# Units of blocks 0, 1-2, 3-4, 5-6 and 7 in an interaction-network kernel, the first one alone spread by matmuls

## The chip, the cores and the metric

One Trainium2 chip, eight cores. Each core takes 64 of the 512 samples and runs the same program on them; no data goes between cores. The time is that of the slowest core, in microseconds on the device. The trace is one execution taken by the hardware profiler. TensorE's clock has two levels, 2.4 GHz (granted clock 1.00) and 1.2 GHz (0.50).

## The reference

39 embedding rows of 16 numbers per sample, three layers of pairwise interaction, each summed over the 16 numbers, then three dense layers:

```python
e = jnp.stack([tbl_f[ids[:, f]] for f in range(39)], axis=1)          # 512 x 39 x 16
def _cin_layer(X0, Xi, W, b):                                          # W: 128 x (39 * Fi)
    return jnp.einsum('hjk,bjd,bkd->bhd', W.reshape(128, 39, Fi), X0, Xi) + b[None, :, None]
Xi, res = e, []
for W, b in ((W0, b0), (W1, b1), (W2, b2)):
    Xi = _cin_layer(e, Xi, W, b)
    res.append(Xi.sum(axis=2))
h = jnp.concatenate(res + [dense_ctx], axis=1)
h = relu(h @ W_top1 + b_top1); h = relu(h @ W_top2 + b_top2); y = h @ W_top3
```

(The loop over the tables is shortened here.)

## The kernel before

A core's 64 samples are eight **blocks** of 8 samples, 128 columns (sample, number) each. The order of work is written out by hand: every engine runs a loop over blocks q = 0 to 7 and **groups** g = 0 to 9 (a group is four of the 39 fields, the last one three), and tables named `..._AT` say after which (q, g) an engine does something else.

**Layer 0** works on **units** of blocks: 0, 1, 2-3, 4-5, 6-7 (`UNITS`). It needs the rows of a unit in two forms on 117 partitions: `common`, each field three times, and `shifted`, seven tiles of the fields turned against each other. VectorE multiplies the two into `products_all` (lines 458 and 473), and TensorE multiplies seven tiles by `w_sb` into `quad_ps` (`layer0`, line 663). The result x1 is kept whole (`x_first`) and split into a high and a low part (`x_hi`, `x_lo`).

The forms come in two ways. Units 0 and 1 (one block each): three gathers by POOL (line 291), masks on VectorE (445), six spreading matmul records on TensorE (613), a split (830, 450), one matmul for `common` (625) and seven turning ones (629), a transpose (639). Units 2 to 4 (two blocks each): five gathers of 128 rows (298); SP then writes the rows to memory in three transfers (379) and reads them back as `common` (389) and `shifted` (394); transposes by `select` (651). The unit by matmuls runs within block 0: spread behind group 1, turned behind group 3, transposed behind group 6, layer 0 behind group 7.

**Layer 1** (`layer1`, line 682): per block and group one matmul of 128 columns against four fields of w1. Block 0, and groups 6 to 9 of block 1, multiply the whole 32-bit values (two records each); all others make three passes over split values, high by high, high by low, low by high. w1 is loaded in five parts (`W1_PARTS`: groups 0; 1-2; 3-5; 6-7; 8-9) on SP's queue (362) and split by ScalarE (814) and VectorE (438). Block 0's groups wait for the part they are in. The results of groups 2, 4, 7 and 9 are scaled and added by VectorE out of two PSUM banks (526), those of the others are scaled by ScalarE out of three banks (858) and added by POOL (315); VectorE reduces a block (535).

**Layer 2** folds x2 into g (722), which is split and multiplied by w2 at the end (781); w2 comes in five parts over w1's place (371) and is split on the way. The dense layers' weights go over `shifted` (427) when the last units' products are made; the dense layers follow (755 to 806).

SP issues its transfers in program order and waits in between: the first picks, constants, w0, second picks; after the second gather of unit 0 has landed, the bias row and parts 0 and 1 of w1; after the third gather part 2; after part 1 has landed part 3; after part 2 part 4; then unit 2's and unit 3's rows; four parts of w2; unit 4's rows; the rest.

Of the kernel before, what the change touches and what calls it, by code (L numbers as in the profile page):

```python
# [7 lines left out]
F32 = mybir.dt.float32  # L8
# [19 lines left out]
UNITS = ((0, 1), (1, 2), (2, 4), (4, 6), (6, 8))  # L28
FIRST_PAIR = 2
PAIRS = len(UNITS) - FIRST_PAIR  # L30
# [52 lines left out]
WHOLE_FROM = 6  # L83
# [17 lines left out]
ROWS_AT = {(2, 8): 3, (4, 2): 4}  # L101
# [11 lines left out]
BIAS_Z1_AT = (6, 0)  # L113

PART_STARTS = {0: (0, TILES_A), 1: (0, TILES_A),
               **{u: tuple(t0 for key in sorted(PRODUCTS_AT) for unit, t0, _ in PRODUCTS_AT[key] if unit == u)
                  for u in range(FIRST_PAIR, len(UNITS))}}
# [4 lines left out]
GATHER_AT = {(0, -1): ((3, 0), (3, 1), (3, 2)), (0, 0): ((3, 3), (3, 4)), (1, 0): ((4, 0),), (1, 1): ((4, 1),),  # L122
             (1, 2): ((4, 2),), (1, 3): ((4, 3), (4, 4))}
# [3 lines left out]
BATCH_END, BATCH_STARTS = (0, 1, 3, 3, 5, 5, 7, 7), (0, 1, 2, 4, 6)  # L127
# [31 lines left out]
def build(nc, picks0, picks1, tables, x_pairs, w0, w1, w2, consts_in, b1_row, ctx_in, wt1, wt1c, wt2,  # L159
          out):  # L160
    with ExitStack() as stack:
# [34 lines left out]
        shifted_of = {}
        for unit in range(FIRST_PAIR, len(UNITS)):
            half = QT * PC * ((unit + 1) % 2)
            shifted_of[unit] = shifted[0:PK, half:half + QT * PC].rearrange("p (t c) -> p t c", t=QT)
# [33 lines left out]
        rows_ps = common_ps[0:PK, 256:256 + PC]  # L233
# [18 lines left out]
        one_gathered = [[sem(f"one_gathered{u}_{g}") for g in range(GATHERS0)] for u in range(FIRST_PAIR)]  # L252
        pair_gathered = [sem(f"pair_gathered{u}") for u in range(PAIRS)]
# [756 lines left out]
```

## Time and profile before

| | |
|---|---|
| median of the runs | 122.39 us (119.5, 122.39, 122.61) |
| the profiled run | 116.87 us, its slowest core's span 114.8 us |
| spans of the eight cores | 112.5 to 114.8 us |
| busy TensorE, VectorE, ScalarE, POOL | 103.8, 74.9, 73.8, 78.9 us |
| moved by the load queues | 11.20 MB, 98 GB/s over the span |

The span runs from the first instruction of a core to its last. Times in rows are microseconds from the span's start. PE is TensorE, DVE VectorE, ACT ScalarE; SPq is SP's queue of transfers, and what stands there is the issue of a transfer, not its bytes.

### The profile page before, as it was taken

How to read it: one execution, taken by the hardware profiler on the slowest of the kernel's cores; microseconds unless marked ns; L12 is line 12 of the kernel's file. 1: busy time of each engine (PE TensorE's matmuls, PEld its weight loads, DVE VectorE, ACT ScalarE, POOL GpSimd, SP SyncE). 2: the span in 40 equal slices, each digit the busy share in tenths (PEclk: the TensorE clock that was granted, in tenths of full speed). 3: DMA queues.
4: the chain of work that ended last, by engine and by line, in shares of the span. 5: the costliest groups of instructions: out<-in, count | busy, mean ns of one | idle time of the engine just before them, and what ended most of it. 6: DMA issues, size and time to landing. Idle time of an engine off the chain costs nothing.

```text
span 114.8 us, 1624 instructions; the slowest of 8 cores (112.5 to 114.8 us)
## 1 busy us (share of the span) xinstructions
PE 103.8 (90%) x461; PEld 77.5 (68%) x461; DVE 74.9 (65%) x184; ACT 73.8 (64%) x248; POOL 78.9 (69%) x71
## 2 busy tenths in 40 slices
PE   0994989958998999998999999899999998999993
PEld 0424963632865766786888788688877776789991
DVE  2224423027999997999588769679899998960100
ACT  4101133328999846989759999986998999510051
POOL 1878788984774999899945977999998979000000
PEclk9999555799999999999999999999999999999998
DMA  2951596721841740794158200000291000000000
GB/s 26 195 168 14 126 380 194 233 21 6 220 133 45 168 138 0 210 388 153 11 115 286 95 6 0 3 0 0 93 423 46 6 0 0 0 0 0 0 0 0
DMA packets 7339, 11.20 MB, mean 98 GB/s; under 512 B 4311, under 2 KB 5188, under 8 KB 7331
## 3 DMA queue, kind: packets, MB, share of 16 engines
q1 hardware_dynamic: 6659, 10.95, 31.5%
q0 software_dynamic: 672, 0.16, 1.8%
q8 instruction: 3, 0.05, 0.2%
q14 instruction: 5, 0.04, 0.1%
HBM read 10.91 MB, written 0.19 MB: 97 GB/s over the span
## 4 chain that ended last, share of the span: by engine, by line
PE 54%; DVE 27%; issue 7%; DMA 5%; ACT 4%; SPq 1%; DVEq 0%
PE a_ps L682 15%; PE quad_ps L663 10%; PE d_ps L682 10%; DVE parts L526 8%; DVE w_lo L438 5%; DMA parts<-w_dram 5%; PE quad_ps L781 4%; DVE x2t L535 4%; DVE w_split L487 2%; PE g_bank L722 2%; ACT parts L858 2%; PE a_ps L712 2%; DVE left L526 2%; PE common_ps L629 1%; DVE products_all L473 1%
## 5 line engine op out<-in xcount | busy, mean ns | idle before, releaser
L858 ACT ACTIVATE parts<-a_ps,xt 128x128 f32<-128x128 f32 x160 | 44.7, 397 | 7.5 <-PE a_ps L682 3.8
L315 POOL TENSOR_TENSOR parts<-parts 128x512 f32<-128x512 f32 x23 | 29.6, 1287 | 10.4 <-ACT parts L858 8.7
L526 DVE SCALAR_TENSOR_TENSOR parts<-d_ps,xt,parts 128x128 f32<-128x128 f32 x88 | 25.2, 341 | 2.8 <-PE d_ps L682 2.6
L682 PE MATMUL a_ps<-w_hi,x_hi 128*128 128x512 f32 x40 | 18.6, 466 | 0.0
L298 POOL DMA_INDIRECT emb<-tables_dram,rows x15 | 15.8, 1050 | 3.4 <-issue 2.9
L663 PE MATMUL quad_ps<-products_all,w_sb 117*128 117x256 f32 (+1 forms) x70 | 17.1, 370 | 1.1 <-DVE products_all L473 0.9
L682 PE MATMUL a_ps<-w_lo,x_hi 128*128 128x512 f32 x40 | 15.9, 398 | 0.5 <-DVE w_lo L438 0.5
L663 PEld LDWEIGHTS quad_ps<-products_all,w_sb 117*128 117x128 f32 x70 | 12.6, 218 | 5.2 <-issue 3.9
L682 PE MATMUL a_ps<-w_hi,x_lo 128*128 128x512 f32 x40 | 15.8, 395 | 0.0
L315 POOL TENSOR_TENSOR left<-parts 128x512 f32<-128x512 f32 x8 | 11.9, 1485 | 1.0
L682 PE MATMUL d_ps<-w_hi,x_hi 128*128 128x512 f32 (+1 forms) x26 | 11.9, 457 | 0.1
L535 DVE TENSOR_REDUCE x2t<-left 128x128 f32<-128x1280 f32 x8 | 11.8, 1477 | 0.0
L858 ACT ACTIVATE left<-a_ps,xt 128x128 f32<-128x128 f32 x32 | 10.4, 518 | 0.8 <-PE a_ps L682 0.6
L682 PE MATMUL a_ps<-w_sb,x_first 128*128 128x512 f32 x16 | 9.7, 717 | 0.6 <-issue 0.6
L682 PE MATMUL d_ps<-w_hi,x_lo 128*128 128x512 f32 (+1 forms) x26 | 9.9, 382 | 0.0
L682 PE MATMUL d_ps<-w_lo,x_hi 128*128 128x512 f32 (+1 forms) x26 | 9.9, 381 | 0.0
L682 PEld LDWEIGHTS a_ps<-w_lo,x_hi 128*128 128x128 f32 x40 | 7.5, 189 | 2.5 <-DVE w_lo L438 0.9
L682 PEld LDWEIGHTS a_ps<-w_hi,x_hi 128*128 128x128 f32 x40 | 7.5, 188 | 2.2 <-issue 0.6
L682 PEld LDWEIGHTS a_ps<-w_hi,x_lo 128*128 128x128 f32 x40 | 7.5, 188 | 2.1 <-DVE x_lo L493 0.3
L605 PE MATMUL a_ps<-parts,no_bias 128*128 128x512 f32 x6 | 5.3, 1052 | 3.1 <-POOL rows L332 3.1
L322 POOL TENSOR_TENSOR diag<-xt,consts 128x312 f32<-128x312 f32 x8 | 7.7, 960 | 0.0
L291 POOL DMA_INDIRECT emb<-tables_dram,rows x6 | 6.5, 1076 | 1.5 <-issue 1.5
(111 smaller groups left out, 160.7 us busy)
## 6 DMA issues: line engine op xcount, KB each, us to landing
w_sb<-w_dram SPq DMA_DIRECT2D x6, 512.0 KB, 6.4
shifted<-x_pairs SPq DMA_DIRECT2D x3, 819.0 KB
parts<-w_dram SPq DMA_DIRECT2D x1, 896.0 KB
w_sb<-w_dram SPq DMA_DIRECT2D x2, 448.0 KB, 7.4
w_sb<-w_dram SPq DMA_DIRECT2D x1, 768.0 KB
shifted<-wt_dram SPq DMA_DIRECT2D x1, 768.0 KB, 5.4
shifted<-wt_dram SPq DMA_DIRECT2D x1, 512.0 KB, 7.0
common<-x_pairs SPq DMA_DIRECT2D x3, 117.0 KB
```

The costliest lines, as they stand in the source:

```text
L291: nc.gpsimd.indirect_dma_start(out=emb0[0:ROWS_G0, u, g, :], out_offset=None, in_=tables[:, :], in_offset=bass.IndirectOffsetOnAxis(ap=row ...
L298: nc.gpsimd.indirect_dma_start(out=emb1[0:rows, p, g, :], out_offset=None, in_=tables[:, :], in_offset=bass.IndirectOffsetOnAxis(ap=rows1[ ...
L315: nc.gpsimd.tensor_tensor(to, parts[:, q % 2, now, :], parts[:, q % 2, more, :], ALU.add).then_inc(pool_added, 1)
L322: nc.gpsimd.tensor_tensor(diag[:, q, :, 0:FIELDS], x, at, ALU.mult).then_inc(diag_ready, 1)
L438: nc.vector.tensor_tensor(w1_lo[:, j0:j1, :], w1_sb[:, j0:j1, :], w1_hi[:, j0:j1, :].bitcast(F32), ALU.subtract).then_inc(w1_lo_ready, 1)
L526: nc.vector.scalar_tensor_tensor(now, d_ps[n % D_RING][:, H * at:H * (at + 1)], xt[:, q, j:j + 1], before, ALU.mult, ALU.add).then_inc(vec ...
L535: nc.vector.tensor_reduce(x2t[:, q % 2, :], left[:, :, :], AX_X, ALU.add).then_inc(x2t_ready, 1)
L605: nc.tensor.matmul(a_ps[2][:, :], no_bias[:, :], warm_rows, start=True, stop=True)
L663: mm = nc.tensor.matmul(quad_ps[:, c0:c0 + wide], w0_sb[:, t, :], products_of(u)[:, t, :], start=(t == 0), stop=(t == QT - 1))
L682: return nc.tensor.matmul(bank[:, 0:H * len(fields)], x[:, 128 * q:128 * (q + 1)], w[:, fields[0]:fields[-1] + 1, :].rearrange("p j h -> p ...
L781: mm = nc.tensor.matmul(z3_split_ps, g_split[:, j, :, :].rearrange("p s b -> p (s b)"), w2_split[:, j, :, :].rearrange("p s h -> p (s h)") ...
L858: last = nc.scalar.activation(to, a_ps[n % A_RING][:, H * at:H * (at + 1)], ACT.Copy, scale=xt[:, q, j:j + 1])
```

## The change

Only block 0 is a unit by matmuls; blocks 1-2, 3-4, 5-6 and block 7 alone go through memory. Unit 1's five gathers follow unit 0's three on POOL; unit 2's come before block 0's adds, unit 4's three in block 3. On SP the second picks are loaded ahead of the constants; unit 1's rows are written between parts 1 and 2 of w1 and read back between parts 2 and 3; the waits between parts of w1 are gone; unit 2's rows follow part 4, the last unit's the last part of w2. VectorE multiplies unit 1 behind groups 2 and 4 of block 0, TensorE transposes blocks 1 and 2 and does four of its layer-0 tiles behind group 6 and three behind group 7; later units are done in blocks 2, 4 and 6. w1's parts are split at earlier places, and block 1's groups 6 and 7 make three passes like groups 0 to 5.

The core of the diff. Left out: the renaming of helpers that lose their unit argument, the removed calls for the old unit 1, and widths that are now read from `WIDE` and `HOME`.

```diff
-UNITS = ((0, 1), (1, 2), (2, 4), (4, 6), (6, 8))
-FIRST_PAIR = 2
-PAIRS = len(UNITS) - FIRST_PAIR
+UNITS = ((0, 1), (1, 3), (3, 5), (5, 7), (7, 8))
+LATER = range(1, len(UNITS))
...
+UNIT_B = [BLK_B * (b1 - b0) for b0, b1 in UNITS]
+WIDE = [D * rows for rows in UNIT_B]
+HOME = [256 * (u % 2) for u in range(len(UNITS))]
+FPG = [128 // rows for rows in UNIT_B]
+GATHERS = [-(-FIELDS // fields) for fields in FPG]
...
-WHOLE_FROM = 6
+WHOLE_FROM = 8
...
-SPREAD_AT, TURN_AT, XT_AT = (0, 1), (0, 3), (0, 6)
-TRANSPOSE_AT = {(1, 3): (2, 3), (2, 8): (4, 5), (4, 2): (6, 7)}
-L0_UNIT_AT = {(0, 7): 1}
-L0_TILES_AT = {(1, 6): (2, (0, 1)), (1, 7): (2, (2, 3, 4)), (1, 8): (2, (5, 6)),
-               **{(3, 1 + t): (3, (t,)) for t in range(QT)}, **{(5, 1 + t): (4, (t,)) for t in range(QT)}}
+TRANSPOSE_AT = {(0, 6): (1, 2), (1, 5): (3, 4), (3, 5): (5, 6), (5, 5): (7,)}
+L0_TILES_AT = {(0, 6): (1, (0, 1, 2, 3)), (0, 7): (1, (4, 5, 6)),
+               **{(2 * u - 2, 1 + t): (u, (t,)) for u in LATER[1:] for t in range(QT)}}
...
-HIGH_X0_AT, STORE_X0_AT = (0, 1), (0, 3)
-HIGH_W1_AT = {(0, 3): 1, (0, 7): 2, (1, 1): 3, (1, 5): 4}
-STORE_XT_AT = {(0, 7): (1,), (1, 3): (2, 3), (2, 8): (4, 5), (4, 2): (6, 7)}
-WHOLE_X1_AT = (0, 7)
-HIGH_X1_AT = {(1, 7): 2, (3, 7): 3, (5, 7): 4}
-ROWS_AT = {(2, 8): 3, (4, 2): 4}
+HIGH_W1_AT = {(0, 1): 1, (0, 5): 2, (0, 8): 3, (1, 1): 4}
+STORE_XT_AT = {(0, 7): (1, 2), (1, 5): (3, 4), (3, 5): (5, 6), (5, 5): (7,)}
+HIGH_X1_AT = {(0, 7): 1, (2, 7): 2, (4, 7): 3, (6, 7): 4}
+ROWS_AT = {(1, 5): 2, (3, 5): 3, (5, 5): 4}
...
-LOW_X0_AT, MULTIPLY_X0_AT = (0, 1), (0, 3)
-LOW_W1_AT = {(0, 4): 1, (0, 9): 2, (1, 9): 3, (2, 2): 4}
-SUM_X1_AT = (0, 7)
-LOW_X1_AT = {(1, 8): 2, (3, 7): 3, (5, 7): 4}
-PRODUCTS_AT = {(1, 2): ((2, 0, 4),), (1, 4): ((2, 4, QT),),
-               (2, 9): ((3, 0, 2),), (3, 0): ((3, 2, 3),), (3, 2): ((3, 3, 5),), (3, 4): ((3, 5, QT),),
-               (4, 9): ((4, 0, 2),), (5, 0): ((4, 2, 3),), (5, 2): ((4, 3, 5),), (5, 4): ((4, 5, QT),)}
+LOW_W1_AT = {(0, 2): 1, (0, 6): 2, (1, 1): 3, (1, 7): 4}
+LOW_X1_AT = {(0, 7): 1, (2, 7): 2, (4, 7): 3, (6, 7): 4}
+PRODUCTS_AT = {(0, 2): ((1, 0, 4),), (0, 4): ((1, 4, QT),),
+               (1, 9): ((2, 0, 2),), (2, 0): ((2, 2, 3),), (2, 2): ((2, 3, 5),), (2, 4): ((2, 5, QT),),
+               (3, 9): ((3, 0, 2),), (4, 0): ((3, 2, 3),), (4, 2): ((3, 3, 5),), (4, 4): ((3, 5, QT),),
+               (5, 9): ((4, 0, 4),), (6, 2): ((4, 4, QT),)}
...
-GATHER_AT = {(0, -1): ((3, 0), (3, 1), (3, 2)), (0, 0): ((3, 3), (3, 4)), (1, 0): ((4, 0),), (1, 1): ((4, 1),),
-             (1, 2): ((4, 2),), (1, 3): ((4, 3), (4, 4))}
+GATHER_AT = {(0, -1): ((2, 0), (2, 1), (2, 2)), (0, 0): ((2, 3), (2, 4)), (1, 0): ((3, 0),), (1, 1): ((3, 1),),
+             (1, 2): ((3, 2),), (1, 3): ((3, 3), (3, 4)), (3, 0): ((4, 0),), (3, 1): ((4, 1),), (3, 2): ((4, 2),)}
...
+            def load_unit(u):
                 sp.wait_ge(x_written[u], 48)
-                src = bass.AP(x_pairs.tensor, p * X_ROWS1 * PC, [[PC, FIELDS], [0, SPT], [1, PC]])
+                src = bass.AP(x_pairs.tensor, u * X_SIZE, [[WIDE[u], FIELDS], [0, SPT], [1, WIDE[u]]])
                 sp.dma_start(common[:, cols_of(u)], src).then_inc(common_loaded[u], 16)
-                if u == 4:
-
-                    sp.wait_ge(multiplied[2], 2)
-                src = bass.AP(x_pairs.tensor, p * X_ROWS1 * PC, [[PC, FIELDS], [QT * PC, SPT], [1, QT * PC]])
+                if u >= 3:
+
+                    sp.wait_ge(multiplied[u - 2], len(PART_STARTS[u - 2]))
...
             sp.dma_start(picks0_sb[:, :], picks0).then_inc(picks0_loaded, 16)
+            sp.dma_start(picks1_sb[:, :], picks1).then_inc(picks1_loaded, 16)
             sp.dma_start(consts[:, :], consts_in).then_inc(consts_loaded, 16)
             sp.dma_start(w0_both, w0).then_inc(w0_loaded, 16)
-            sp.dma_start(picks1_sb[:, :], picks1).then_inc(picks1_loaded, 16)
-
-            sp.wait_ge(one_gathered[0][1], 16)
+
+            sp.wait_ge(first_gathered[1], 16)
             sp.dma_start(b1_rows[:, :], b1_row.to_broadcast([128, H])).then_inc(b1_loaded, 16)
             load_w1(0)
             load_w1(1)
-            sp.wait_ge(one_gathered[0][2], 16)
+            write_unit(1)
             load_w1(2)
-            sp.wait_ge(w1_loaded[1], 16)
+            load_unit(1)
             load_w1(3)
-            sp.wait_ge(w1_loaded[2], 16)
             load_w1(4)
-            write_pair(2)
-            load_pair(2)
-            write_pair(3)
-            load_pair(3)
+            write_unit(2)
+            load_unit(2)
             load_w2(0)
             load_w2(1)
             load_w2(2)
             load_w2(3)
-            write_pair(4)
-            load_pair(4)
+            write_unit(3)
+            load_unit(3)
             load_w2(4)
-
-
-            sp.wait_ge(multiplied[3], 4)
-            sp.wait_ge(multiplied[4], 4)
+            write_unit(4)
+            load_unit(4)
+
+
+            for u in (3, 4):
+                sp.wait_ge(multiplied[u], len(PART_STARTS[u]))
...
                 if t0 == 0:
                     dve.wait_ge(shifted_loaded[u], 16)
-                    if u == FIRST_PAIR:
+                    if u == 1:
                         dve.wait_ge(common_loaded[u], 16)
                     else:
-                        dve.wait_ge(rows_copied, u - 2)
+                        dve.wait_ge(rows_copied, u - 1)
 
                         dve.wait_ge(l0_summed, u - 1)
-                wide = 128 * (UNITS[u][1] - UNITS[u][0])
-                rows = common[:, cols_of(u)] if u < 3 else rows_ps
+                rows = common[:, cols_of(u)] if u == 1 else rows_ps[:, 0:WIDE[u]]
...
-                    if (q, g) == SPREAD_AT:
-                        for gather in range(GATHERS0):
-                            spread_first(1, gather)
-                    if (q, g) == TURN_AT:
-                        turn_first(1)
-                    if (q, g) == XT_AT:
-                        transpose_first(1)
                     for ahead in TRANSPOSE_AT.get((q, g), ()):
                         transpose(ahead)
-                    if (q, g) in L0_UNIT_AT:
-                        layer0(L0_UNIT_AT[q, g], range(QT))
```

## Rows read from the trace of the kernel before

**Rows 1.** Busy time by stretch: stretch, length, engines, granted clock, DMA share, GB/s.

```profile
8.50:11.40 2.90, 1.28 (x10) 1.11 (x11) 1.48 (x5) 0.32 (x2) 2.49 (x3) 1.00 0.12 13
11.50:21.60 10.10, 9.41 (x32) 6.94 (x31) 2.83 (x7) 3.45 (x12) 8.02 (x10) 0.50 0.75 231
13.00:18.00 5.00, 4.45 (x16) 3.57 (x16) 0.81 (x4) 0.87 (x2) 3.87 (x4) 0.50 0.93 314
23.00:25.00 2.00, 0.82 (x6) 0.39 (x4) 0.30 (x1) 0.27 (x1) 1.57 (x3) 1.00 0.31 26
28.00:33.00 5.00, 4.62 (x23) 3.11 (x23) 5.00 (x13) 4.99 (x16) 3.45 (x3) 1.00 0.75 201
32.50:99.00 66.50, 64.71 (x277) 50.08 (x276) 58.59 (x145) 58.09 (x203) 55.62 (x43) 1.00 0.31 96
```

**Rows 2.** The chain that ended last, in order of time: start, length, what.

```profile
1.63 5.92 DMA parts<-w_dram
...
16.59 3.75 PE a_ps L682 x4
20.34 1.28 PE g_bank L613 x6
...
23.43 1.18 issue
...
39.25 0.87 PE quad_ps L663 x4
40.11 0.86 PE d_ps L682 x2
...
55.42 0.70 PE d_ps L682 x3
...
98.91 2.15 PE a_ps L712 x8
```

**Rows 3.** Timeline of TensorE: start, length, line, operation, idle before.

```profile
32.51 0.69 PE L682 MATMUL a_ps<-w_hi,x_hi 128*128 128x512 f32 x1
...
35.80 0.51 PE L682 MATMUL a_ps<-w_lo,x_hi 128*128 128x512 f32 x1 [0.49 <-DVE w_lo L438]
```

**Rows 4.** Timeline of SP's queue: issues of transfers.

```profile
2.10 0.42 SPq L399 DMA_DIRECT2D picks_sb<-picks_dram  x1
...
25.59 0.93 SPq L389 DMA_DIRECT2D common<-x_pairs  x1
26.57 0.78 SPq L394 DMA_DIRECT2D shifted<-x_pairs  x1
...
53.10 1.45 SPq L379 DMA_DIRECT2D x_pairs<-emb  x3
55.65 0.83 SPq L389 DMA_DIRECT2D common<-x_pairs  x1
...
79.55 0.34 SPq L427 DMA_DIRECT2D shifted<-ctx_in_dram  x1
```

**Rows 5.** The first line of the page.

```profile
span 114.8 us, 1624 instructions; the slowest of 8 cores (112.5 to 114.8 us)
```

**Rows 6.** Timeline of POOL and VectorE: the third and sixth gather, a mask's wait.

```profile
6.11 0.98 POOL L291 DMA_INDIRECT emb<-tables_dram,rows  x1 [0.27 <-issue]
...
10.21 0.98 POOL L291 DMA_INDIRECT emb<-tables_dram,rows  x1 [0.27 <-issue]
...
18.12 0.29 DVE L445 TENSOR_TENSOR parts<-emb,consts 104x128 f32<-104x128 f32 x1 [0.83 <-DMA emb<-tables_dram,rows]
```

**Rows 7.** Landings by tile: the gathered rows; the tile of the last weights.

```profile
DMA to landing us min/median/max: 1.6/3.2/5.5
...
DMA to landing us min/median/max: 3.4/4.7/7.0
```

**Rows 8.** Timeline of VectorE: unit 2's products.

```profile
36.69 1.64 DVE L473 TENSOR_TENSOR products_all<-shifted,common 117x1024 f32<-117x1024 f32 x1
...
39.29 2.02 DVE L473 TENSOR_TENSOR products_all<-shifted,common 117x768 f32<-117x768 f32 x1
```

More of the change, by code:

```diff
@@ L112 @@
 REDUCE_AT = {(1, 4): 0, (2, 4): 1, (3, 4): 2, (4, 4): 3, (5, 4): 4, (6, 4): 5, (7, 2): 6}
-BIAS_Z1_AT = (6, 0)
-PART_STARTS = {0: (0, TILES_A), 1: (0, TILES_A),
+BIAS_Z1_AT = (7, 0)
+PART_STARTS = {0: (0, TILES_A),
                **{u: tuple(t0 for key in sorted(PRODUCTS_AT) for unit, t0, _ in PRODUCTS_AT[key] if unit == u)
-                  for u in range(FIRST_PAIR, len(UNITS))}}
+                  for u in LATER}}
 LOW_G_AT = {(2, 5): 0, (3, 6): 1, (4, 5): 2, (5, 2): 3, (6, 2): 4, (7, 2): 5}
@@ L188, in build @@
         picks0_sb, picks1_sb = sb("picks0_sb", [ROWS_G0, PICKS0], I32), sb("picks1_sb", [128, PICKS1], I32)
-        rows0 = sb("rows0", [ROWS_G0, FIRST_PAIR, GATHERS0], I32)
-        rows1 = sb("rows1", [128, PAIRS, GATHERS1], I32)
+        rows0 = sb("rows0", [ROWS_G0, GATHERS0], I32)
+        rows1 = sb("rows1", [128, GATHER_OF[-1]], I32)
         passed = sb("passed", [128, 1], I32)
-        emb0 = sb("emb0", [ROWS_G0, FIRST_PAIR, GATHERS0, D])
-        emb1 = sb("emb1", [128, PAIRS, GATHERS1, D])
+        emb0 = sb("emb0", [ROWS_G0, GATHERS0, D])
+        emb1 = sb("emb1", [128, GATHER_OF[-1], D])
         shifted = sb("shifted", [128, QT * 512])
[L196 to L199, printed above, removed]
+        shifted_of = {unit: shifted[0:PK, QT * HOME[unit]:QT * (HOME[unit] + WIDE[unit])]
+                      .rearrange("p (t c) -> p t c", t=QT) for unit in LATER}
         common = sb("common", [PK, COLS])
@@ L377, in write @@
                 def write(row, g0, g1, rows):
-                    dst = bass.AP(x_pairs.tensor, (p * X_ROWS1 + row) * PC, [[D, rows], [FPG1 * PC, g1 - g0], [1, D]])
-                    sp.dma_start(dst, emb1[0:rows, p, g0:g1, :]).then_inc(x_written[u], 16)
-                write(0, 0, GATHERS1 - 1, 128)
-                write(FIELDS, 0, DUP_G1, 128)
-                write(FPG1 * (GATHERS1 - 1), GATHERS1 - 1, GATHERS1, LAST_G1)
-            def load_pair(u):
-                p = u - FIRST_PAIR
+                    dst = bass.AP(x_pairs.tensor, u * X_SIZE + row * WIDE[u],
+                                  [[D, rows], [FPG[u] * WIDE[u], g1 - g0], [1, D]])
@@ L387, in load_pair @@
+                    at = GATHER_OF[u]
+                    sp.dma_start(dst, emb1[0:rows, at + g0:at + g1, :]).then_inc(x_written[u], 16)
+                last = GATHERS[u] - 1
+                write(0, 0, last, 128)
+                write(FIELDS, 0, REPEATED[u], 128)
+                write(FPG[u] * last, last, last + 1, UNIT_B[u] * (FIELDS - FPG[u] * last))
+            def load_unit(u):
                 sp.wait_ge(x_written[u], 48)
-                src = bass.AP(x_pairs.tensor, p * X_ROWS1 * PC, [[PC, FIELDS], [0, SPT], [1, PC]])
+                src = bass.AP(x_pairs.tensor, u * X_SIZE, [[WIDE[u], FIELDS], [0, SPT], [1, WIDE[u]]])
@@ L489, in low_x1 @@
             def low_x1(u):
-                cols, c0 = cols_of(u), 128 * UNITS[u][0] % 512
-                wide = cols.stop - cols.start
+                cols, c0, wide = cols_of(u), HOME[u], WIDE[u]
                 dve.wait_ge(x1_hi_ready, u)
@@ L654, in layer0 @@
             def layer0(u, tiles):
-                c0, wide = 128 * UNITS[u][0] % 512, 128 * (UNITS[u][1] - UNITS[u][0])
+                c0, wide = HOME[u], WIDE[u]
                 if tiles[0] == 0:
@@ L948, in picks_of @@
     def picks_of(ids):
-        ones = [by_gather(ids[:, BLK_B * u:BLK_B * (u + 1)], FPG0) for u in range(FIRST_PAIR)]
-        pairs = [by_gather(ids[:, BLK_B * b0:BLK_B * b1], FPG1) for b0, b1 in UNITS[FIRST_PAIR:]]
-        bases = [by_gather(np.repeat(first[:, None], n, axis=1), f) for n, f in ((BLK_B, FPG0), (PAIR_B, FPG1))]
-        return np.concatenate(ones + bases[:1], axis=1), np.concatenate(pairs + bases[1:], axis=1)
+        by_row = np.repeat(first[:, None], B, axis=1)
+        rows_of = lambda values, u: values[:, BLK_B * UNITS[u][0]:BLK_B * UNITS[u][1]]
+        return (np.concatenate([by_gather(rows_of(values, 0), FPG0) for values in (ids, by_row)], axis=1),
+                np.concatenate([by_gather(rows_of(values, u), FPG[u]) for values in (ids, by_row) for u in LATER],
+                               axis=1))
     tables = np.concatenate([a[f"tbl_{f}"] for f in range(FIELDS)], axis=0)
```

209 lines of the change are left out of this document (88 added, 121 removed).

## Prediction, made before the changed kernel was run

> **What bounds the kernel now.** I read the stages first [rows 1]. From 32.5 to 99 us TensorE is busy 64.71 of 66.50 us; no other engine is above 58.6. So behind block 1's start the span is TensorE's own work, and what the change does there is a count of matmuls. Ahead of it the picture is another one: from 11.5 to 21.6 TensorE runs at the granted clock 0.50, the lower of its two levels (1.2 instead of 2.4 GHz), and in 23 to 25 it is busy 0.82 of 2 us. The order of time of the chain [rows 2] shows the start: the load of w0 (5.92 us), the first unit's spreading, block 0's first two groups at half clock (3.75 us), unit 1's spreading behind them (1.28 us), a wait of 1.18 us ahead of unit 1's turns, and block 1's first matmul follows at 32.51 [rows 3]. The last place to look is the load queue [rows 4], because the change lets block 0 depend on it: one queue on SP carries w1, the rows written to memory and read back, and w2.
>
> The sum below is made on core 7, the profiled one: span 114.8 us, run 116.87 us, so 2.1 us lie around it. The median of the runs shown is 122.39 us, 1.047 times the profiled run; I carry my result over by that ratio. The spans of the cores reach from 112.5 to 114.8 us [rows 5], so 2 us of core 7 are its own. A measurement of this kernel can tell about 2% from no change; here that is 119.9 to 124.8 us.
>
> **What is removed.** Unit 1 no longer goes through masks, a spread, turns and a transpose by matmuls. On TensorE that takes away 1.28 us of spread at half clock, the 1.18 us wait [rows 2] and the turns and the transpose. Three masks and two small operations on VectorE and ScalarE go too; these engines were not full there.
>
> **What block 1's start may cost at most.** Layer 0 does the same columns in all (eight blocks), but three blocks instead of two are now done before block 1 starts. Four records at 256 wide take 0.87 us [rows 2], so one unit of 14 records takes 3.04 us, and one block 1.52 us; that much less is left behind the start. Block 1's groups 6 and 7 go from two whole passes (0.86 us) to three split ones (0.70 us): 2 x 0.16 = 0.32 us. The wait of 0.49 us for w1's low part [rows 3] goes, since part 2 is now split ahead of block 1. Together 2.3 us. So the changed kernel breaks even if block 1 starts at 32.5 + 2.3 = 34.8 us. Everything that matters is when it can start.
>
> **What is late: the start itself.** The second list of rows to pick is now loaded ahead of the constants and w0. Its issue holds SP for 0.42 us [rows 4], 0.47 with the gap, and the load of w0 stands in the chain. I take the whole 0.47 us (below: nothing, if w0's 5.92 us were limited by the memory). Block 0 then begins at 17.05, and groups 0 to 2, by 3.75 us for two and the rise of the clock near 21.6, end at about 22.0.
>
> **What is late: the rows of unit 1.** They take five gathers on POOL. Its three gathers for unit 0 end at 7.1 [rows 6]; I add 0.7 for the picks, and five gathers at 0.98 us and a gap of 0.27 end at 14.0. When do they land? The sixth gather was issued at 10.21, and VectorE still waited for it until 18.12 [rows 6]: 7.9 us, while the loads of w1 moved. The shortest landing is 1.6 us [rows 7], which gives 15.6. Part 2 of w1 (0.77 MB) is no longer ahead, so I take 17.3, nearer to the late row.
>
> Behind them in SP's queue wait the three writes (1.45 us of issue), then part 2 of w1, then the two loads of unit 1, then parts 3 and 4. Group 3 of block 0 needs part 2; group 6 needs part 3; before, these were issued as soon as parts 0 and 1 had landed. From the first write to the issue of the first load took 2.55 us where nothing stood in the way (53.10 to 55.65) [rows 4]. So part 2 is issued at 18.75, the loads of unit 1 at 19.85 and 20.8, part 3 at 21.6.
>
> The queue then moves 0.77 + 0.12 + 0.82 + 0.51 = 2.22 MB in that order. Unit 2's two loads in the old kernel were issued at 25.59 and 26.57 and moved in 28 to 33 at 201 GB/s [rows 1, 4]: 2.4 us from issue to bytes. Plain w1 loads moved at 314 GB/s in 13 to 18 [rows 1]. With these, part 2 moves from 21.15 to 23.6, unit 1's rows at 260 GB/s (the middle of both rates) to 27.2, part 3 to 28.9.
>
> TensorE: group 3 starts at 23.7 instead of 22.0, groups 3 to 5 take 3 x 0.86 and end at 26.3, group 6 starts at 29.0. VectorE multiplies from 27.3: 1.64 us, then one group's adds (about 1), then 2.02 [rows 8], done at 32.0, which the matmuls hide: group 6 0.86, two small transposes some 0.3, four tiles 1.74, group 7 0.86, three tiles 1.30, group 8 and the shorter group 9 0.86 and 0.65, together 6.6 us. While VectorE waits for these rows, group 4's adds stand behind the wait; TensorE meets them only at group 7. Block 1 starts at 35.6: 0.8 us behind break-even, at full clock.
>
> **The clock.** TensorE would be busy 2.6 us of the 7.0 from 22.0 to 29.0, with pauses of 1.7 and 2.7 us. In 8.5 to 11.4 it was busy 1.28 of 2.90 us, and then the clock fell to half; in 23 to 25, with a pause of 1.18 us, it held [rows 1, 2]. The pauses to come are longer than the one that it outlived, so I take the fall. After the first dense group at 16.59 it took until about 21.6 for the clock to return: 5.0 us at half. Each microsecond at half does half the work, so I take 2.5 us more (bounds: nothing; 5.0 us, if it stays down for 10 us as from 11.5 to 21.6).
>
> The Trainium skill (TensorE: Matmul & The Clock Gate, HAM oscillation) warns of this pattern: a wait for loads between bursts of matmuls sends the array back to half clock, and the next burst starts cold. By it the 2.5 us are due; by the held clock of 23 to 25 alone they are not, and the sum would stop at 0.8 us.
>
> **What I cost at nothing.** Unit 2's rows stand behind part 4 of w1 (0.45 MB, to 30.4): 2.55 us for the writes, 2.4 and 4.7 us for the loads, there at 40. They are first multiplied at the end of block 1, ten groups of 0.70 us behind 35.6, so at 42.6 at the earliest: 2.6 us of cover. The next unit's chain stands where unit 4's stood, behind four loads of w2. POOL's three gathers for unit 4 (0.98 us each) fall into block 3; POOL is idle 10.9 of the 66.50 us from 32.5 on [rows 1], and takes them there. Without that cover they cost up to 2.9 us. VectorE's products for the last unit go from block 5 to block 6, and so do its layer-0 matmuls (1.52 us), which give them about their own time. The weights of the last layers were asked for at 79.55 [rows 4]; now they wait for block 6's products, a block (some 9 us) later. With 2 us of issue and the slowest landing of 7.0 us [rows 7] they are there at 97.6, and TensorE wants them at 98.9 [rows 2]: 1.3 us of cover at worst.
>
> **Sum.** 0.8 + 2.5 = 3.3 us: span 118.1, run 120.2, on the scale of the median 122.39 x 120.17 / 116.87 = 125.8 us.
>
> **Rivals.** *The clock holds.* The same pauses, no fall: +0.8 us, run 117.7, 123.2 us. For it: the held clock of 23 to 25. Against: the longer pauses.
>
> *The rows come in time* (other side). If the gathers land 1.6 us after issue, at 15.6, the first bytes of part 2 follow its issue (17.05) by 1.6 us and all moves at 314 GB/s, part 3 is there at 18.65 + 7.1 = 25.7. Groups 3 to 5 run through to 24.6, a pause of 1.1 us is left, such as the clock outlived before, and block 1 starts at 32.3: 2.5 us won, run 114.4, 119.8 us. It decides from part 3's landing: before 28.2 at full clock it is no loss, before 25.9 a gain over 2%. For it: less stands in the queue while the gathers run. Against: the sixth gather's 7.9 us.
> The Trainium skill (DMA: Bandwidth & Descriptors, Queues, rings and completion order) says that each engine takes turns between its queues, packet by packet, so that gathers need not wait for a long load. By that rule alone this rival's 15.6 stands; the trace's 7.9 us disagrees.
>
> *All is later.* Everything at 201 GB/s with 2.4 us ahead, gathers at 18.1: part 3 at 18.1 + 1.45 + 2.4 + 11.0 = 33.0, block 1 at 39.6, and the clock's 2.5: +7.3 us, run 124.2, 130.0 us. Against it: w1's own 314 GB/s.
>
> **How the numbers follow.** Forecast 0.46 (124.2 to 128.5; 0.06 of it within 2%), clock holds 0.20 (0.18 within, 0.02 faster), rows in time 0.24 (0.16 faster, 0.08 within), later 0.10. That makes faster 0.18, within 2% 0.32, slower 0.50. The range 119.5 to 129.5 leaves out about 0.12 below and 0.07 above.
>
> **What would show it.** Right: group 3 and group 6 of block 0 start after waits for w1's load, the latter near 29; the clock row goes to 0.50 after it; block 1 begins at 36 to 38.5; behind it the kernel is 2.3 us shorter than before. Wrong: SP's first write of unit 1 before 16, or group 6 starting before 27, or the clock at 1.00 throughout; and if the stretch behind block 1's start is not shorter, the count of matmuls was not what bound it.

## The result and the profile after

The changed kernel takes 124.46 us (median of 10 runs, from 122.28), the kernel before 118.88 us beside it (median of 10, from 116.94): 1.043 times the time before, 95% interval 1.031 to 1.056. The profiled execution took 126.16 us, its slowest core (core 6) 124.4 us; the eight spans reach from 117.4 to 124.4, before from 112.5 to 114.8 [rows 5]. Below, where a run has no ratio, the cores of one die were longer than the others in most of its executions, and cores 4 to 7, the other die, are compared instead.

Against core 7 of before (span 114.8), core 6 is 9.6 us longer, more than the 5.6 us between the medians (the profiled executions took 126.16 and 116.87 us). Block 1 starts at 41.61 instead of 32.51, 9.1 us later; behind it stand 82.8 us instead of 82.3. So nearly all of the loss was made ahead of block 1, and the stretch behind it gave nothing back on this core. First TensorE's timeline, as in [rows 3]: start, duration, engine, line, operands, and the idle time ahead with what ended it.

```profile
17.43 3.75 PE L653 MATMUL a_ps<-w_sb,x_first 128*128 128x512 f32 x4 [0.55 <-issue]
...
23.93 1.13 PE L653 MATMUL a_ps<-w_sb,x_first 128*128 128x512 f32 x2 [1.75 <-DMA w_sb<-w_dram]
...
31.96 2.05 PE L653 MATMUL a_ps<-w_sb,x_first 128*128 128x512 f32 x2 [5.19 <-DMA w_sb<-w_dram]
...
41.61 0.69 PE L653 MATMUL a_ps<-w_hi,x_hi 128*128 128x512 f32 x1
...
51.98 0.67 PE L634 MATMUL quad_ps<-products_all,w_sb 117*128 117x256 f32 x2 [0.85 <-DVE products_all L463]
...
67.41 0.64 PE L622 MATMUL common_ps<-consts,common 117*128 117x39 f32 x4 [1.52 <-DMA common<-x_pairs]
```

Group 3 of block 0 waits 1.75 us for part 2 of w1, group 6 waits 5.19 us for part 3. On the eight cores, group 6 always waits for part 3 (2.2 to 5.2 us), group 3 on five of them for part 2. Two later waits follow: 0.85 us for VectorE's products of unit 2 (0.62 to 0.64 us at this kind of place before), and 1.52 us for unit 3's rows at the transposes. Group 6 starts at 28.4 to 32.2 and block 1 at 36.6 to 41.6. The windows of core 6, as in [rows 1] (busy time and count of TensorE, its weight loads, VectorE, ScalarE and POOL, then granted clock, transfer share, GB/s):

```profile
16.00:21.00 5.00, 4.45 (x10) 2.12 (x9) 1.02 (x2) 2.02 (x6) 2.80 (x3) 0.50 0.45 33
21.00:27.00 6.00, 4.03 (x9) 1.37 (x7) 2.57 (x5) 3.40 (x10) 4.10 (x4) 0.97 0.76 226
27.00:31.00 4.00, 0.00 (x0) 0.00 (x0) 0.24 (x1) 2.32 (x5) 2.48 (x2) 1.00 0.94 262
31.00:32.00 1.00, 0.04 (x1) 0.07 (x1) 1.00 (x2) 0.00 (x0) 0.00 (x0) 0.79 0.67 254
32.00:38.00 6.00, 6.00 (x14) 4.32 (x15) 3.56 (x6) 1.32 (x6) 2.09 (x2) 0.50 0.19 33
...
70.00:75.00 5.00, 5.00 (x18) 4.01 (x17) 2.73 (x9) 4.18 (x14) 4.79 (x4) 0.75 0.27 73
```

From 27 to 31 us TensorE has no matmul while the transfers run at 262 GB/s; then its clock stands at 0.50, the lower level, for the six busy microseconds from 32 to 38. It falls once more after the wait at 67. All eight cores show such a fall ahead of block 1. The queue of loads on SP, as in [rows 4]:

```profile
8.79 0.33 SPq L394 DMA_DIRECT2D b_rows<-b_row_dram  x1
9.16 0.91 SPq L353 DMA_DIRECT2D w_sb<-w_dram  x2
17.12 1.47 SPq L371 DMA_DIRECT2D x_pairs<-emb  x3
18.63 0.43 SPq L353 DMA_DIRECT2D w_sb<-w_dram  x1
20.91 0.93 SPq L381 DMA_DIRECT2D common<-x_pairs  x1
21.88 0.79 SPq L386 DMA_DIRECT2D shifted<-x_pairs  x1
22.71 0.99 SPq L353 DMA_DIRECT2D w_sb<-w_dram  x2
```

SP stands from 10.1 to 17.12 for unit 1's gathers. From the issue of the first write to that of the first load go 3.8 us; part 2 lands 5.3 us after its issue, part 3 9.2 us. The chain of waits in order of time (start, duration, what) tells of the second wait, as [rows 2] told of the start before:

```profile
53.70 1.31 POOL left L309
55.16 0.96 POOL emb L292
56.42 3.68 DMA emb<-tables_dram,rows
60.53 0.51 SPq L371
61.08 1.53 DMA x_pairs<-emb
62.63 4.74 DMA common<-x_pairs
67.41 0.64 PE common_ps L622 x4
```

Unit 3's gathers stand between POOL's additions of block 1; from the last of them to the rows are 11 us.

### The profile page after: what moved, and what is told of

It reads as the page before. It is cut to its first block, busy times and chain, and to the rows that moved or that the text cites. A ratio compares the mean times of both kernels' runs of the same rounds, so it can differ in the third digit from the quotient of the medians.

```text
span 124.4 us, 1602 instructions; the slowest of 8 cores (117.4 to 124.4 us)
## 1 busy us (share of the span) xinstructions
PE 106.2 (85%) x450; PEld 79.7 (64%) x450; DVE 72.7 (58%) x180; ACT 73.8 (59%) x247; POOL 77.8 (63%) x71
## 4 chain that ended last, share of the span: by engine, by line
PE 32%; DVE 9%; DMA 8%; POOL 3%; ACT 2%; issue 2%; SPq 1%; DVEq 0%
PE a_ps L653 10%; PE d_ps L653 7%; DMA common<-x_pairs 4%; PE quad_ps L743 4%; DMA emb<-tables_dram,rows 3%; DVE w_split L477 3%; PE quad_ps L634 3%; DVE x2t L524 2%; DVE parts L515 2%; ACT parts L817 2%; PE a_ps L683 2%; POOL emb L292 2%; PE g_bank L693 1%; DMA x_pairs<-emb 1%; POOL left L309 1%
## 5 line engine op out<-in xcount | busy, mean ns | idle before, releaser
L817 ACT ACTIVATE parts<-a_ps,xt 128x128 f32<-128x128 f32 x160 | 45.5, 423 | 13.6 <-PE a_ps L653 13.6
L309 POOL TENSOR_TENSOR parts<-parts 128x512 f32<-128x512 f32 x23 | 30.2, 1313 | 16.3 <-ACT parts L817 15.4
L292 POOL DMA_INDIRECT emb<-tables_dram,rows x18 | 19.3, 1072 | 4.1 <-issue 3.2
L634 PE MATMUL quad_ps<-products_all,w_sb 117*128 117x256 f32 (+1 forms) x70 | 19.8, 402 | 1.3 <-DVE products_all L463 1.1
L653 PE MATMUL a_ps<-w_hi,x_hi 128*128 128x512 f32 x41 | 20.0, 488 | 0.0
L634 PEld LDWEIGHTS quad_ps<-products_all,w_sb 117*128 117x128 f32 x70 | 14.5, 234 | 5.2 <-issue 3.1
L653 PE MATMUL a_ps<-w_hi,x_lo 128*128 128x512 f32 x41 | 16.5, 402 | 0.2 <-DVE x_lo L482 0.2
L653 PE MATMUL a_ps<-w_lo,x_hi 128*128 128x512 f32 x41 | 16.5, 403 | 0.0
L653 PE MATMUL d_ps<-w_hi,x_lo 128*128 128x512 f32 (+1 forms) x27 | 10.7, 396 | 0.0
L653 PEld LDWEIGHTS a_ps<-w_sb,x_first 128*128 128x128 f32 x14 | 3.1, 245 | 11.1 <-issue 8.3
L515 DVE SCALAR_TENSOR_TENSOR parts<-d_ps,xt,b_rows 128x128 f32<-128x128 f32 x8 | 2.8, 348 | 9.3 <-PE d_ps L653 9.3
```

The lines of the kernel that those rows point to most:

```text
L292: nc.gpsimd.indirect_dma_start(out=emb1[0:rows, at, :], out_offset=None, in_=tables[:, :], in_offset=bass.IndirectOffsetOnAxis(ap=rows1[0: ...
L309: nc.gpsimd.tensor_tensor(to, parts[:, q % 2, now, :], parts[:, q % 2, more, :], ALU.add).then_inc(pool_added, 1)
L515: nc.vector.scalar_tensor_tensor(now, d_ps[n % D_RING][:, H * at:H * (at + 1)], xt[:, q, j:j + 1], before, ALU.mult, ALU.add).then_inc(vec ...
L634: mm = nc.tensor.matmul(quad_ps[:, c0:c0 + wide], w0_sb[:, t, :], products_of(u)[:, t, :], start=(t == 0), stop=(t == QT - 1))
L653: return nc.tensor.matmul(bank[:, 0:H * len(fields)], x[:, 128 * q:128 * (q + 1)], w[:, fields[0]:fields[-1] + 1, :].rearrange("p j h -> p ...
L817: last = nc.scalar.activation(to, a_ps[n % A_RING][:, H * at:H * (at + 1)], ACT.Copy, scale=xt[:, q, j:j + 1])
```

## The experiments

All are compared with runs of the kernel before on the same chip; a ratio is to its time, with the 95% interval in brackets. The theory: the rows of unit 1 and the loads of w1 in one queue keep TensorE waiting, and the pauses cost again through the clock. Rivals: the order of the queue alone, the second wait, or the clock alone.

**The pauses filled.** Idle matmuls into a bank that nobody reads, two ahead of group 3 and four ahead of group 6 of block 0:

```diff
+FILL_AT = {(0, 3): 2, (0, 6): 4}
...
+                    fill(FILL_AT.get((q, g), 0))
                     layer1(q, g)
```

> The changed kernel with two idle matmuls of 0.86 us ahead of block 0's group 3 and four ahead of group 6, into a bank that nothing reads. They take the place of most of the two pauses and change no transfer. If the clock's fall is a part of the loss, the granted clock stays at 1.00 from about 22 us on, group 6 starts where it did (28 to 32), and block 1 starts 1.7 to 3 us sooner: ratio near 1.02 (1.015 to 1.03). If the pauses themselves are all of the loss, the ratio stays at 1.04 or gets worse by the matmuls' own time.

Measured: 121.78 us, ratio 1.035 (1.018 to 1.051). The same windows of core 0, TensorE busy by the idle matmuls:

```profile
22.00:27.00 5.00, 4.39 (x11) 1.78 (x10) 2.47 (x5) 2.52 (x8) 3.70 (x3) 1.00 0.98 283
27.00:31.00 4.00, 4.00 (x11) 1.55 (x9) 0.85 (x1) 2.83 (x7) 2.85 (x3) 1.00 0.83 228
32.00:38.00 6.00, 6.00 (x27) 4.27 (x25) 4.60 (x10) 2.39 (x10) 3.17 (x2) 1.00 0.29 59
```

The clock stays at 1.00, in 32 to 38 us 27 matmul records fit instead of 17 on core 0 of the changed kernel (its clock there 0.65), and the spans are 116.7 to 119.8. From group 6 to block 1 go 6.4 to 6.5 us on every core, in the changed kernel 8.2 to 9.7: there the fall of the clock cost 1.7 to 3.2 us. Block 1 starts at 36.2 to 38.8, in the mean of the cores 1.8 us sooner. In the whole time less is shown: the ratio falls from 1.043 to 1.035, and the two intervals overlap. The rest of the loss remains.

**The clock held from the start as well.** The same, and seven small idle matmuls ahead of block 0 (four before the first spread, three before the turns):

```diff
+                if g == 0:
+                    hold(4)
                 spread_first(g)
+            hold(3)
             turn_first()
```

> The changed kernel with the same seven idle matmuls ahead of block 0, and two ahead of its group 3 and four ahead of its group 6; the result is untouched. Theory (in the changed kernel the rows and part 3 of w1 set the start, the clock only adds to it): the first groups run at full clock but meet longer waits for w1; group 6 still starts at 28.5 to 32 us, block 1 at 36 to 38.5, and the time is that of the run with the six alone, 3 to 4% over the kernel before. Rival (all that was lost is the clock): block 1 starts at 32 to 34 us and the kernel comes out at or below the time before.

Measured: 122.89 us, ratio 1.053 (1.032 to 1.074). Groups 0 to 2 run at full clock (2.01 us for four records instead of 3.75) and then wait longer; core 3:

```profile
15.58 2.01 PE L665 MATMUL a_ps<-w_sb,x_first 128*128 128x512 f32 x4 [0.73 <-DMA w_sb<-w_dram]
...
26.32 2.08 PE L665 MATMUL a_ps<-w_sb,x_first 128*128 128x512 f32 x2 [6.15 <-DMA w_sb<-w_dram]
```

Block 1 still starts at 34.7 to 41.0, and the time isn't told apart from that of the run with the six alone, somewhat above the 3 to 4% expected. Part 3 lands at 27.6 to 32.4 us, in the changed kernel at 28.2 to 32.1: a faster TensorE in block 0 does not bring the loads sooner. What it alone is worth this run doesn't tell. The clock fell on most cores behind the longer wait of group 3 (2.08 us for its two records above), and the four idle matmuls ahead of group 6 held it behind part 3's landing, by up to 3.0 us (core 1).

**The order of the queue.** All of w1 ahead of unit 1's write and loads:

```diff
             load_w1(1)
-            write_unit(1)
             load_w1(2)
-            load_unit(1)
             load_w1(3)
             load_w1(4)
+            write_unit(1)
+            load_unit(1)
```

> The changed kernel with all five parts of w1 issued ahead of unit 1's rows. If the order in the queue made the loss, groups 3 and 6 of block 0 start without a wait, the rows of unit 1 land little later than in the changed kernel (near 31), TensorE waits once for their products, and block 1 starts 2 us or more sooner than in the changed kernel (36.6 to 41.6): ratio to the kernel before near 1.02. If the bytes alone made it (2.7 MB have to come in before block 0 can end, in whatever order), the wait of groups 3 and 6 comes back in one piece at the layer-0 tiles, the clock falls as before, and the ratio stays within 1.03 to 1.06.

Measured: 123.53 us, ratio 1.051 (1.039 to 1.064). The waits for w1 go and one of 4.4 to 6.7 us comes back at layer 0 of unit 1; core 0:

```profile
30.70 3.75 PE L634 MATMUL quad_ps<-products_all,w_sb 117*128 117x256 f32 x8 [4.67 <-DVE products_all L463]
```

Block 1 starts at 37.8 to 41.0. The order decides who waits, not how long.

**The chain of gathers and writes taken away.** Unit 1's two loads read w1's bytes, wait for nothing, and stand behind part 2 (first run) or behind part 3 (second run); the writes follow part 4, and blocks 1 and 2 don't compute the samples' own results:

```diff
-                sp.wait_ge(x_written[u], 48)
+                if u > 1:
+                    sp.wait_ge(x_written[u], 48)
+                data, at = (w1.tensor, 0) if u == 1 else (x_pairs.tensor, u * X_SIZE)
...
```

> The changed kernel with unit 1's two loads taken from w1's data instead of its gathered rows, right behind part 2 of w1, so that they wait for no gather and no write; its rows are still written, behind part 4. The second and third block's results are therefore not the samples' own. The bytes through the queue are the same. If the late rows (gathers, writes, the wait between) are the cause, TensorE waits less than 1.5 us in block 0, the clock holds, block 1 starts at 31 to 33, and the kernel is faster than the one before: ratio 0.95 to 0.98. If the bytes are the cause, the parts of w1 behind the rows are still late (group 6 at 26 or later) and the ratio is 1.00 to 1.03.

> The changed kernel with unit 1's two loads reading other data of the same bytes, without waiting for gathers or writes (so blocks 1 and 2 don't compute the samples' own), and part 3 of w1 issued ahead of them; the writes of unit 1 follow part 4. Against the run where the rows went ahead of part 3, this tells order from bytes. Theory (with the chain of gathers and writes gone, what is left is the bytes in one queue in an unlucky order): group 6 starts without a wait of over 1 us on all cores, the clock holds, one wait of 1 to 3 us is left for the rows at the layer-0 tiles, block 1 starts at 31.5 to 33.5, and the time is that of the kernel before, within 1%. Rival (the bytes themselves are too many by then): the rows come so late that the wait for them is over 4 us, the clock falls on most cores, block 1 starts behind 35 and the time is 2% or more over the kernel before.

Measured: behind part 2 119.61 us, ratio 1.019 (1.008 to 1.030); behind part 3 120.51 us, ratio 1.007 (1.005 to 1.010). In the first, cores 0, 4 and 6 start block 1 at 32.0 to 33.3 with the clock held; on the other five group 6 waits 2.3 to 3.2 us for part 3, the clock falls, and block 1 starts at 35.2 to 38.0. In the second group 6 follows group 5 without a wait, but the products wait for the rows, up to 3.6 us. So it went between its two theories: the time is that of before within 1%, yet on five cores the clock fell. Core 0 there, the wait and the windows:

```profile
30.36 3.75 PE L636 MATMUL quad_ps<-products_all,w_sb 117*128 117x256 f32 x8 [3.37 <-DVE products_all L465]
```

```profile
16.00:20.00 4.00, 3.45 (x11) 2.34 (x11) 0.98 (x2) 0.87 (x2) 1.97 (x3) 0.50 0.99 340
20.00:24.00 4.00, 4.00 (x8) 1.70 (x7) 0.77 (x3) 3.00 (x9) 0.64 (x1) 0.70 1.01 267
24.00:26.00 2.00, 2.00 (x6) 0.84 (x5) 1.72 (x3) 1.46 (x6) 1.85 (x2) 1.00 0.83 215
26.00:28.00 2.00, 0.99 (x6) 0.60 (x4) 0.19 (x1) 2.00 (x5) 1.67 (x3) 1.00 0.66 137
```

w1 moves at 340 GB/s; while the rows move, from 20 to 26 us, the rate falls to 267 and 215 GB/s. (The 137 GB/s behind that are mostly part 4's rest and the small packets of the writes.) By the ratios the chain costs 2.4 or 3.6 of the 4.3%. But even without it the 0.94 MB of rows that the change puts ahead of block 1 leave no gain; no run took these bytes away.

**The second wait.** The transposes of blocks 5 and 6, and the copies behind them, three groups later:

```diff
-TRANSPOSE_AT = {(0, 6): (1, 2), (1, 5): (3, 4), (3, 5): (5, 6), (5, 5): (7,)}
+TRANSPOSE_AT = {(0, 6): (1, 2), (1, 5): (3, 4), (3, 8): (5, 6), (5, 5): (7,)}
...
```

> The changed kernel with the transposes of blocks 5 and 6 and the copies that belong to them behind group 8 of block 3 instead of group 5, 2.1 us later. If the wait for unit 3's rows there (0.45 to 1.5 us on four of eight cores, with a fall of the clock behind the longest) is a part of the loss, the wait is gone, no core's clock falls behind block 1, and the slowest core gains 0.5 to 3 us: ratio 1.02 to 1.04. If it only shows on disturbed executions, the ratio stays at 1.04.

Measured: 124.22 us, ratio 1.056 (1.044 to 1.068). The wait goes from the transposes and comes back on every core at layer 0 of unit 3, since the products need the copied rows (core 6):

```profile
67.84 0.67 PE L634 MATMUL quad_ps<-products_all,w_sb 117*128 117x256 f32 x2 [1.49 <-DVE products_all L463]
```

The clock no longer falls behind block 1, the stretch behind block 1 is 80.9 to 81.2 us, and nothing is gained. The second wait is no main part of the loss.

**Three passes alone,** in the kernel before, with parts 2 and 3 of w1 split sooner:

```diff
-WHOLE_FROM = 6
+WHOLE_FROM = 8
-HIGH_W1_AT = {(0, 3): 1, (0, 7): 2, (1, 1): 3, (1, 5): 4}
+HIGH_W1_AT = {(0, 3): 1, (0, 6): 2, (0, 9): 3, (1, 5): 4}
-LOW_W1_AT = {(0, 4): 1, (0, 9): 2, (1, 9): 3, (2, 2): 4}
+LOW_W1_AT = {(0, 4): 1, (0, 8): 2, (1, 1): 3, (2, 2): 4}
```

> The kernel before with one part of the change alone: block 1's groups 6 and 7 in three passes instead of two whole ones, parts 2 and 3 of w1 split in block 0 and at the start of block 1. The prediction's term for it: 2 x 0.16 us and the wait of 0.3 to 0.5 us for w1's low part behind block 1's start, together 0.6 to 0.8 us, 0.5 to 0.7% faster. Rival (VectorE and ScalarE have no room for the split while they make unit 1's rows): the splits stand ahead of unit 1's products, TensorE waits for those, block 1 starts up to 2 us later and the kernel is 1% or more slower.

Measured: 119.56 us, ratio 1.015 (0.983 to 1.047), so the time tells nothing; the stretch behind block 1 does: 83.0 us instead of 82.3 on core 7 (83.0 to 83.4 on six others, 87.0 on core 5, which started block 1 at 28.4 already). The wait for w1's low part went; VectorE's split now stands ahead of unit 2's products, and TensorE waits for those:

```profile
37.41 1.10 PE L663 MATMUL quad_ps<-products_all,w_sb 117*128 117x256 f32 x4 [0.87 <-DVE products_all L473]
```

**The clock held in the kernel before,** with the same seven idle matmuls.

> The kernel before with seven idle matmuls of 128 columns on zeros in TensorE's pauses ahead of block 0 (four ahead of the first spread, three ahead of the turns); the result is untouched. Theory (a pause costs through the clock): the clock does not fall at 11.5 us but holds, so turns, layer 0 and block 0's first two groups, 8.4 us at half clock on core 7 (1.28 + 3.33 + 3.75), take about half; block 1 starts 3 to 4 us sooner, at 27 to 28.5 us, and the kernel is 3 to 4% faster. Rival (the loads and gathers set the start whatever TensorE's clock): the groups now wait for w1 instead, block 1's start moves by less than 1 us, the time stays within 1%. Third: the idle matmuls delay the chain and the clock falls all the same: 0.5 us slower.

Measured: 119.29 us beside 118.81, no ratio. On cores 4 to 7 the median span is 111.65 us (16 spans) against 112.65 (48). Core 7:

```profile
14.78 2.00 PE L687 MATMUL a_ps<-w_sb,x_first 128*128 128x512 f32 x4 [0.55 <-ACT x_first L833]
...
26.42 0.69 PE L687 MATMUL a_ps<-w_hi,x_hi 128*128 128x512 f32 x1
...
49.96 0.83 PE L668 MATMUL quad_ps<-products_all,w_sb 117*128 117x256 f32 x2 [2.10 <-DVE products_all L473]
```

There block 1 starts at 26.4, 6.1 us sooner than in the kernel before, but 2.1 us go back to the products of unit 3, and the clock falls behind that on this core: 85.3 us stand behind the start instead of 82.3. On cores 4 to 7 block 1 starts at 26.4 to 29.7 (30.4 to 32.5 before), and of these some 4 us about 1.0 is left in the spans. On cores 1 and 3 block 1 started at 34.7 and 35.4. Core 1 waits there for ScalarE's copy of x1, which comes 5.6 us after the last matmul of layer 0:

```profile
20.83 0.37 ACT L833 ACTIVATE x_first<-quad_ps,consts 128x128 f32<-128x128 f32 x1 [7.25 <-remote]
```

The profile puts ScalarE's idle time down to "remote", another core or a queue that it doesn't know; its cause stays open. So the start can be 4 us sooner where ScalarE is in time, and most of that is given back.

**The broadcast of b1.** Its 64 KB stand ahead of w1. Moved behind part 2, in the changed kernel and in the one before:

```diff
-            sp.dma_start(b1_rows[:, :], b1_row.to_broadcast([128, H])).then_inc(b1_loaded, 16)
             load_w1(0)
...
             load_w1(2)
+            sp.dma_start(b1_rows[:, :], b1_row.to_broadcast([128, H])).then_inc(b1_loaded, 16)
```

> The changed kernel with one load moved: the row of biases b1, broadcast to 128 partitions, is issued behind part 2 of w1 instead of ahead of part 0; the result is untouched. Theory (the gathers of unit 1 land as late as 17.1 us because the broadcast and w1's loads are ahead of them, the broadcast for some 4 us): they land at 13 to 15, the first write follows at once, and block 1 starts 2 to 3 us sooner, at 34.5 to 38.5 on the cores; the loss falls from 4.3 to about 2%. Rival (w1's 0.77 MB of parts 0 and 1 alone keep the gathers back): the first write stays at 16.5 to 17.5 us, block 1 and the time stay within 0.5 us.

> The kernel before with the broadcast of b1 issued behind part 2 of w1 instead of ahead of part 0; the result is untouched. Theory (the broadcast keeps the sixth gather until 18.1 us on core 7): the gather lands at 14 to 15, the wait of 1.18 us ahead of unit 1's turns goes from the cores that have it, and the slowest core gains 1 to 2 us; the time falls by 1 to 1.5%. Rival (w1's parts alone do it): the gather still lands behind 17 us, and the time is unchanged within 0.5%.

Measured: changed kernel 126.9 us, ratio 1.063 (1.048 to 1.077); before 120.75 us beside 119.8, no ratio, its sixth gather still waited for until 17.8 and 19.1 us on cores 5 and 7. In the changed kernel the gathers came sooner, as the theory had it, but block 1 starts at 40.2 to 44.1, later than without the move. Core 6, SP's queue, then rows of the transfers from 0 to 36 us in 40 slices (busy tenths, GB/s):

```profile
14.85 1.47 SPq L371 DMA_DIRECT2D x_pairs<-emb  x3
...
19.30 0.92 SPq L381 DMA_DIRECT2D common<-x_pairs  x1
```

```profile
DMA  0027996930006991049559978259997898610430
GB/s 0 1 21 116 195 223 199 337 128 27 9 0 134 367 369 39 0 46 35 37 122 362 320 74 20 13 87 335 218 285 205 200 251 316 229 66 0 41 31 0
```

From 20.7 to 24.3 us (slices 24 to 27 of the 40) 74, 20, 13 and 87 GB/s move: these are the broadcast's 512-byte packets, now ahead of the rows. Group 6 starts at 32.02 on this core, as before the move (31.96). So the broadcast was put behind w0, where it can move ahead of w1:

> The changed kernel with the broadcast of b1 issued right behind w0, ahead of the wait for unit 0's gathers, so that it moves in the pause of the transfers between 8 and 11 us; the result is untouched. Moving it behind part 2 brought the first write of unit 1 from 17.1 to 14.9 us, but put the broadcast ahead of the rows, and group 6 came at 31 to 34.7. Theory (the broadcast holds the transfer engines for some 3 to 4 us wherever it stands in the queue): now the first write comes at 14 to 15.5, group 6 starts 2 to 3 us sooner, at 26 to 29.5, block 1 at 33.5 to 37.5, and the loss falls from 4.3 to 1 to 2.5%. Rival (early it holds back w0 or unit 0's gathers by as much): block 0 starts 2 us or more later than 17.4 and the time stays. Third: it moves only once w1's parts are queued, as before: nothing changes.

Measured: 124.16 us, ratio 1.051 (1.041 to 1.060). The first write comes at 15.42 on core 6, yet the loads at 20.06: 4.6 us between, not 3.8, while part 2, issued at 16.93, moves beside the writes. Block 1 starts at 36.1 to 39.8, some 1 us sooner than in the changed kernel and not at 33.5 to 37.5 as expected; the time is not told apart from its 124.46. The last run, the kernel before with this early broadcast and the seven idle matmuls:

> The kernel before with the broadcast of b1 right behind w0 and the seven idle matmuls ahead of block 0; the result is untouched. Theory: with the broadcast out of the way the sixth gather lands by 16 us, the clock holds in block 0, and block 1 starts at 26 to 28.5 on all cores; unit 2's rows then make TensorE wait about 2 us in block 1 or 2, so that some 1 to 2.5 us are left: 1 to 2% faster than before. Rival (block 1's start is bought back in full by unit 2's rows, or w1 now bounds): the time stays within 1%.

Measured: 121.88 us beside 119.09, no ratio; cores 4 to 7 have a median span of 110.95 us (32 spans) against 112.95 (44), and there block 1 starts at 26.7 to 28.1, as expected. But cores 1 and 3 start block 1 at 37.9 and 35.7, as above behind ScalarE's copy of x1, which comes after 6.5 and 7.1 us of idle time. No version was shown to beat the kernel before.

## Why the prediction was right or wrong

**Slower, by the mechanism named:** right. Group 6 waits for w1 on all cores and group 3 on five, the clock goes to 0.50 behind the second wait, and block 1 starts late. The sizes were too small: six cores start block 1 behind the 36 to 38.5 that I gave, and by ratio it is 1.043 where I forecast 1.028. That the 125.8 us lie near the 124.46 is partly luck: the median 122.39 that I scaled by was above the 118.88 of ten runs.

**Gathers landed at 17.3, part 2 issued at 18.75, landed at 23.7:** 17.12, 18.63 and 23.9 measured on core 6 (first write at 15.8 to 17.4 on all). Block 0 at 17.05: 17.43. I took w1's loads for the cause of so late a landing. Moving the broadcast of b1 alone, which I had not counted, brought the first write to 14.8 to 15.5 and 15.4 to 16.0.

**"From the first write to the issue of the first load took 2.55 us where nothing stood in the way":** too short on five cores. It took 2.6 to 2.7 us on cores 0, 1 and 5, 3.1 to 3.8 on four others and 5.3 on core 3. I had put part 2 into the queue behind the writes myself and priced the writes as if alone, though the kernel before had a price from behind w1 as well: 4.0 us on core 7, from 21.57 to 25.59. In the run with the early broadcast it is 2.7 to 4.8 us. There the gathers land at 15.4 to 16.0, as the rival of rows in time had them, and group 6 still starts at 29.2 to 31.0 instead of 25.7.

**Part 3 at 29.0:** the step that failed by most. It is 32.0 on core 6 (28.4 to 32.2 on all), and on cores 0 and 1, where the term above was right, still 31.6 and 32.1. From its issue to its landing go 7.2 to 10.1 us on the eight cores, where I had 7.4. I let part 3 follow the rows and end; but from 23.9 to 32.0, at the 226 to 262 GB/s of the windows, some 2 MB moved, and the rows and part 3 are 1.45 MB. Part 4's 0.45 MB, issued with part 3, makes up most of the difference: in the trace its packets of 3,584 bytes move between part 3's of 4,096 bytes from 27 us on, and nearly all of them (124 of 128) have begun by 32.0. No run was made on this alone.

**The clock, 2.5 us:** from part 3's landing to block 1 I had 6.6 us at full clock; it took 41.61 - 31.96 = 9.65, so 3.05 us more (8.2 to 9.7 on all cores). With the pauses filled it took 6.4 to 6.5, so both the 6.6 and the size of the clock's term are borne out. The Trainium skill (TensorE: Matmul & The Clock Gate, HAM oscillation) says that a wait between bursts starts the next one cold. The trace agrees on cores 0, 5, 6 and 7, where group 6 starts at half clock after 4.4 to 5.2 us (2.04 or 2.05 us for its two records); on the other four it took 1.18 to 1.54 us after 2.2 to 3.3 us, and the clock fell behind it.

**2.3 us shorter behind block 1:** 82.1 to 82.4 became 80.5 to 81.6 on seven cores, so some 1.4 us in the median, and 82.8 on core 6. "The next unit's chain stands where unit 4's stood" failed: the transposes moved from (4, 2) to (3, 5), and on four cores they wait 0.45 to 1.52 us for rows. The sum of that stretch also left out that the products' wait grows from 0.64 to 0.85 us. The 0.32 us for three passes, done alone, was lost again on VectorE. What is left of the difference was not measured.

**The break-even of 34.8** was that of core 7. Six cores of before started block 1 at 30.4 to 31.8 with the same 82.2 us behind; for them 1.4 us less behind means a break-even of 31.8 to 33.2. I noted that 2 us of core 7 were its own, and did not use it.

## What to carry to other kernels

Data that is written to memory and read back pays for its writes, their landing and its loads, each beside whatever else is queued by then: price the chain with the loads that the change itself puts next to it. Before work is moved off an engine that waits anyway, count the bytes that must land ahead of it; here, with 0.94 MB more ahead of block 1, the kernel came out 0.7 to 1.9% slower even without that chain, in spite of 1.4 us less behind it. Read the start on all cores, not on the slowest one alone.

## What had not been expected of the hardware

A broadcast of one 512-byte row to 128 partitions, 64 KB, holds the transfers of a core at 13 to 87 GB/s for some 3 to 4 us, against 340 GB/s of w1, behind part 2 no less than ahead of part 0. Gathers fare badly beside it: on core 6 of the changed kernel none of their packets moves from 10 to 15 us. With the broadcast moved behind w0 or part 2, 124 and 128 of their packets move in the same five microseconds beside w1, and the last gather, whose issue on POOL begins at 13.10 and 12.52, lets SP write at 15.42 and 14.85. The Trainium skill (DMA: Bandwidth & Descriptors, Queues, rings and completion order) lets queues take turns packet by packet. These two runs agree with it, and so do cores 2, 5 and 7 of the changed kernel, where gathers move beside w1 from 13 to 15 us. Its core 6 doesn't: there w1 alone moves from 13.6 us, when the broadcast is done, to 15. Why is open.

Seven matmuls of 128 columns in the pauses ahead of block 0 kept the clock at 1.00 through 8 to 25 us on six cores of the kernel before, where on core 7 it had stood at 0.50 for 10 us [rows 1].
